# Four graph layers on one core: node indices kept in SBUF, node phases written out step by step, their stores issued from ScalarE's queue

## The diff under test

The constants, the edge indices and n0 become one phase, `front_phase`, in which VectorE does the small pieces between the steps of n0. It no longer makes the node's own row of layer 0; it stores the turned x (`x_cols`) in its place, and n1 loads that and multiplies it by the ninth matrix itself, into PSUM. `make_bounds` leaves `nidx` and `ninv` in SBUF instead of storing them, and the indirect transfers and DVE read them there. The node phases are written out whole (`run_flat`), with constant offsets and without the loop. Loads stay with SP, three steps ahead and without waits for stores; stores go to ACT's queue, three steps behind. In n2, n3 and n4 gathers run two steps ahead, not one; in n1 and n5 none.

```diff
...
@@ -78,6 +78,15 @@
     edge(range(ring * last, count - min(offset for _, offset in stages)))
 
 
+def run_flat(count, ring, stages):
+
+
+    for m in range(-max(offset for _, offset in stages), count - min(offset for _, offset in stages)):
+        for stage, offset in stages:
+            if 0 <= m + offset < count:
+                stage(Step(0, m + offset, ring))
+
...
-def make_constants(K):
+def front_phase(K, table0, x_cols):
...
+            half = RELS0 // 2
+            sp.dma_start(K.w0[:, 0:half * P].rearrange("i (r o) -> i r o", o=P),
+                         io["w0"][0:half].rearrange("r i o -> i r o")).then_inc(w_loaded, 16)
+            sp.dma_start(K.b0[:, :], io["b0"].rearrange("r o -> (r o)").partition_broadcast(P)).then_inc(w_loaded, 16)
+
+            def load(s):
+                if s.n >= R:
+                    sp.wait_ge(flat, s.n - R + 1)
+                sp.dma_start(x[s.k][:, :, :], io["x"][s.n * B:(s.n + 1) * B, :]
+                             .rearrange("(t p) f -> p t f", p=P)).then_inc(s_ld[s.k], 16)
+
+            def store(s):
+                sp.wait_ge(flipped, s.n + 1)
+                sp.dma_start(x_cols[:, s.n * B:(s.n + 1) * B], xt[s.k][:, :]).then_inc(s_xt[s.k], 16)
+                sp.wait_ge(made, T * (s.n + 1))
+                sp.dma_start(table0[s.n * B * RELS0:(s.n + 1) * B * RELS0, :]
+                             .rearrange("(t p r) f -> p t (r f)", p=P, r=RELS0),
+                             h[s.k][:, :, :]).then_inc(s_st[s.k], 16)
+
+            run_flat(N, R, [(load, 2), (store, -1)])
+            for k in range(R):
+                sp.wait_ge(s_st[k], 16 * in_slot(k))
+                sp.wait_ge(s_xt[k], 16 * in_slot(k))
+
+        @block.scalar
+        def _(act):
+            half = RELS0 // 2
+
...
+            def flip(s):
+                act.wait_ge(flat, s.n + 1)
+                if s.n >= R:
+                    act.wait_ge(product, T * (s.n - R + 1))
+                    act.wait_ge(s_xt[s.k], 16 * s.turn)
+                act.activation(xt[s.k][:, :], pt[s.n % 2][:, :], ACT.Copy).then_inc(flipped, 1)
+
+            def put_tables(s):
+                if s.n == 10:
+                    act.wait_ge(i_made, 1)
+                    act.dma_start(K.idx0, rel8[:, :]).then_inc(stored, 16)
+                    act.dma_start(K.idx3, rel32[:, :]).then_inc(stored, 16)
+                if s.n == 17:
+                    act.wait_ge(i_made, 2)
+                    for a, b in ((keep, K.keep), (cap, K.cap), (relb, K.rel)):
+                        act.dma_start(b.rearrange("(p j) -> p j", p=P), a[:, :]).then_inc(stored, 16)
+
+            run_flat(N, R, [(flip, 0), (put_tables, 0)])
+            act.wait_ge(stored, 16 * 5)
...
+            def turn(s):
+                if s.n >= 2:
+                    pe.wait_ge(flipped, s.n - 1)
+                pe.wait_ge(s_ld[s.k], 16 * (s.turn + 1))
+                for j in range(T):
+                    ins = pe.transpose(pt[s.n % 2][:, j * P:(j + 1) * P], x[s.k][:, j, :], K.ident[:, :])
+                ins.then_inc(flat, 1)
+
+            def multiply(s):
+                pe.wait_ge(flipped, s.n + 1)
+                for j in range(T):
+                    tile = s.n * T + j
+                    pe.wait_ge(made, max(tile - 1, 0))
+                    for half in range(2):
+                        ins = pe.matmul(pm[2 * (j % 2) + half][:, :], xt[s.k][:, j * P:(j + 1) * P],
+                                        K.w0[:, half * B:(half + 1) * B], start=True, stop=True)
+                    ins.then_inc(product, 1)
+
...
+            def make(s):
+                if s.n >= R:
+                    dve.wait_ge(s_st[s.k], 16 * s.turn)
+                for j in range(T):
+                    dve.wait_ge(product, s.n * T + j + 1)
+                    for half in range(2):
+                        at = slice(half * B, (half + 1) * B)
+                        ins = dve.tensor_tensor(h[s.k][:, j, at], pm[2 * (j % 2) + half][:, :], K.b0[:, at], ALU.add)
+                    ins.then_inc(made, 1)
+
...
+            def extra(s):
+                if s.n in between:
+                    between[s.n]()
+
             dve.memset(K.filler[:, :], -HUGE)
...
-            dve.wait_ge(chain, 6)
-            dve.tensor_scalar(K.rules[:, :], K.rules[:, :], float(P) ** -0.5, None, ALU.mult)
-
...
     NTN = K.NTN
-    K.node_idx = K.dram("node_idx", (NTN // T, P, T, 2), I32)
-    K.node_inv = K.dram("node_inv", (NTN // T, P, T, 2))
+    K.nidx = sb(K.ctx, "nidx", [P, NTN, 2], I32)
+    K.ninv = sb(K.ctx, "ninv", [P, NTN, 2])
+    nidx, ninv = K.nidx, K.ninv
     cnt = K.count
     with ExitStack() as t:
         names = ("tot", "running", "ones_n", "upto", "before", "end", "start", "has", "shift", "shift_if",
...
-        @block.sync
-        def _(sp):
-            sp.wait_ge(made, 2)
-            for a, b in ((nidx, K.node_idx), (ninv, K.node_inv)):
-                sp.dma_start(b.rearrange("s p t a -> p s t a"),
-                             a[:, :, :].rearrange("p (s t) a -> p s t a", t=T)).then_inc(stored, 16)
-            sp.wait_ge(stored, 16 * 2)
 
         @block.gpsimd
...
-            dve.tensor_tensor(ninv[:, :, 1], inverse[:, :], has[:, :], ALU.mult).then_inc(made, 1)
+            dve.tensor_tensor(nidx[:, :, 1], shift_if[:, :], node_f[:, :], ALU.add)
+            dve.tensor_tensor(ninv[:, :, 1], inverse[:, :], has[:, :], ALU.mult)
 
 
...
             def load(s):
 
-                hold(sp, free, varied[NORMS - 1] if NORMS else fresh, done(s, R))
-                if makes:
-                    hold(sp, free, turned, done(s, R))
-                if gathers:
-                    hold(sp, free, s_rows[s.k], 16 * T * s.turn)
-                    if scatters:
-                        hold(sp, free, s_sc[s.k], 16 * T * s.turn)
-                    sp.dma_start(ids[s.k][:, :, :], K.node_idx[bass.ds(s.n, 1), :, :, :]
-                                 .rearrange("o p t a -> (o p) t a")).then_inc(s_ld[s.k], 16)
-                    sp.dma_start(inv[s.k][:, :, :], K.node_inv[bass.ds(s.n, 1), :, :, :]
-                                 .rearrange("o p t a -> (o p) t a")).then_inc(s_ld[s.k], 16)
+                hold(sp, free, varied[NORMS - 1] if NORMS else projected, done(s, R) if NORMS else halves(s, R))
+                if kind == "max":
+                    hold(sp, free, owned, done(s, R))
+                    sp.dma_start(xin[s.k][:, :], self_in[:, s.n * B:(s.n + 1) * B]).then_inc(s_ld[s.k], 16)
                 if kind == "lse":
-                    hold(sp, free, projected, halves(s, R))
-                    sp.dma_start(xt[s.k][:, :], xt_in[:, bass.ds(s.n * B, B)]).then_inc(s_ld[s.k], 16)
+                    sp.dma_start(xt[s.k][:, :], xt_in[:, s.n * B:(s.n + 1) * B]).then_inc(s_ld[s.k], 16)
                 else:
                     sp.dma_start(x[s.k][:, :, :], rows_of(x_in, s)).then_inc(s_ld[s.k], 16)
-                if kind == "max":
-                    sp.dma_start(own[s.k][:, :, :], rows_of(self_in, s)).then_inc(s_ld[s.k], 16)
-
-            def store(s):
-                if kind != "start":
-                    hold(sp, free, fresh, done(s))
-                    sp.dma_start(rows_of(x_out, s), xn[s.k][:, :, :]).then_inc(s_st[s.k], 16)
-                if kind == "gat":
-                    hold(sp, free, flipped, done(s))
-                    sp.dma_start(xt_out[:, bass.ds(s.n * B, B)], xt[s.k][:, :]).then_inc(s_st[s.k], 16)
-                if makes:
-                    hold(sp, free, made, tiles(s))
-                if kind == "start":
-                    sp.dma_start(table[bass.ds(s.n * B * RELS0, B * RELS0), :]
-                                 .rearrange("(t p r) f -> p t (r f)", p=P, r=RELS0),
-                                 h[s.k][:, :, 0:RELS0 * P]).then_inc(s_st[s.k], 16)
-                    sp.dma_start(rows_of(self_out, s), h[s.k][:, :, RELS0 * P:]).then_inc(s_st[s.k], 16)
-                elif makes:
-                    sp.dma_start(rows_of(table, s), h[s.k][:, :, 0:P]).then_inc(s_st[s.k], 16)
-
-            if kind == "start":
-                run(sp, N, R, [(load, 2), (store, -1)])
-            else:
-                run(sp, N, R, ([(store, -3 if kind == "mix" else -2)] if n_st else []) + [(load, 2)])
-            if n_st:
-                for k in range(R):
-                    sp.wait_ge(s_st[k], 16 * n_st * in_slot(k))
+
+            run_flat(N, R, [(load, 3)])
             if kind == "gat":
 
                 rest = [(n, r) for n in range(K.EP // RING // B, K.NTN) for r in range(2 * RELS_NODE, RELS, RELS_EDGE)]
...
         @block.gpsimd
         def _(pool):
             def gather(s):
-                pool.wait_ge(s_ld[s.k], 16 * n_ld * (s.turn + 1))
                 pool.wait_ge(varied[0] if NORMS else fresh, done(s, R))
-                pool.sem_inc(issued, 1)
                 for j in range(T):
                     pool.indirect_dma_start(rows[s.k][:, j, :], None, rows_in,
```

(183 more changed lines are left out.)

141 lines of the change are left out of this document (77 added, 64 removed).

## What the kernel has to compute

```python
def layer0(x):   # 8 relations, maximum over the edges of a node
    hw = einsum('ni,rio->rno', x, weight)             # 9 matrices: 8 relations and the node's own
    agg = segment_max(hw[rel, src] + bias[rel], dst)  # 0 where a node has no edge
    return relu(hw[-1] + agg + bias[-1])
def layer1(x):   # mean over the edges
    return relu(segment_sum((x @ W.T + b)[src], dst) / maximum(count, 1))
def layer2(x):   # attention with 4 heads, softmax over the edges of a node
    ...
def layer3(x):   # 32 relations, softmax of key and query scores over (relation, dst), layer norm at the end
    ...
    proj = einsum('nd,rdo->nro', x, W_r)
    out = segment_sum(proj[src, edge_type] * attn_mean, dst) + bias
    return relu(norm(out) * gamma + beta)
x = norm(x + layer0(x))
x = norm(x + layer1(x))
x = norm(x + layer2(x))
x = norm(x + layer3(x))
```

## Baseline

| what | before |
|---|---|
| time, median of 3 runs (lowest to highest) | 12984.08 us (12981.1 to 12986.02) |
| profiled execution: time, span | 12992.79 us, 12991.1 us |
| busy: PE, PE weight loads | 7628.8 us (59%), 4867.1 us (37%) |
| busy: DVE, ACT, POOL | 8654.7 us (67%), 4821.4 us (37%), 8849.8 us (68%) |
| granted TensorE clock, mean | 0.756 of full speed |
| moved by DMA | 2543.08 MB, mean 196 GB/s |
| stores of the n0 phase | 25 of 2048 KB (table0), 25 of 256 KB (self0) |
| stores of `table_rel` by n3 and n4 | 200 of 512 KB |

### One profiled run, no edit

One profiled execution on the slowest core, in us unless ns is written; L12 is line 12 of the kernel. 1 busy time (PEld: TensorE's weight loads), 2 busy tenths in 40 slices (PEclk: granted clock), 3 DMA queues, 4 the chain that ended last, 5 costly groups with the idle time before them and its releaser, 6 DMA issues. The chain is left out here.

```text
span 12991.1 us, 179578 instructions
## 1 busy us (share of the span) xinstructions
PE 7628.8 (59%) x32597; PEld 4867.1 (37%) x32597; DVE 8654.7 (67%) x12301; ACT 4821.4 (37%) x9290; POOL 8849.8 (68%) x8654
## 2 busy tenths in 40 slices
PE   6444444433333336666666667888888875666662
PEld 3333333333333224444444433444444423444441
DVE  5555554422222239999999946999999926677767
ACT  0111111211111115555555535666666642333333
POOL 1777776677777658888888745555555566777775
PEclk9555555555555558888888889999999987788876
DMA  7555555666666535555555568888888878899985
GB/s 255 132 131 132 132 132 125 180 184 184 184 184 184 141 87 138 139 139 138 140 138 139 131 214 254 281 282 282 281 282 280 282 268 235 246 259 255 256 254 149
DMA packets 3139828, 2543.08 MB, mean 196 GB/s; under 512 B 599380, under 2 KB 2750680, under 8 KB 3139736
## 3 DMA queue, kind: packets, MB, share of 16 engines
q1 hardware_dynamic: 1685048, 1038.24, 28.7%
q10 hardware_dynamic: 1176576, 930.34, 21.6%
q0 software_dynamic: 278112, 573.54, 18.2%
HBM read 1371.79 MB, written 1169.10 MB: 196 GB/s over the span
## 5 line engine op out<-in xcount | busy, mean ns | idle before, releaser
L560 POOL DMA_INDIRECT e_g<-table,e_ix x6272 | 6575.3, 1048 | 2762.6 <-issue 1805.5
L580 PE MATMUL e_pg<-ident,e_g 128*128 128x128 f32 x7840 | 1716.6, 358 | 3067.8 <-DMA e_g<-table,e_ix 2299.8
L883 ACT ACTIVATE e_out<-e_po 128x512 f32<-128x512 f32 x1960 | 1159.2, 591 | 3608.9 <-PE e_po L620 3503.9
L580 PEld LDWEIGHTS e_pg<-ident,e_g 128*128 128x128 f32 x7840 | 1147.1, 180 | 3568.6 <-issue 1771.1
L560 POOL DMA_INDIRECT e_g<-table_rel,e_ix x1568 | 1479.5, 944 | 570.5 <-issue 443.9
L620 PE MATMUL e_po<-ident,e_o 128*128 128x128 f32 x7840 | 1613.4, 344 | 17.2 <-ACT e_out L886 7.2
L620 PEld LDWEIGHTS e_po<-ident,e_o 128*128 128x128 f32 x7840 | 1284.5, 185 | 530.3 <-issue 491.3
L768 DVE TENSOR_TENSOR_SCAN e_o<-e_keepr,e_o,e_pg 128x512 f32<-128x512 bf16 x392 | 501.6, 1280 | 1465.4 <-PE e_pg L580 1465.4
L768 DVE TENSOR_TENSOR_SCAN e_o<-e_capr,e_o,e_pg 128x512 f32<-128x512 bf16 x392 | 501.8, 1280 | 982.9 <-PE e_pg L580 944.4
L591 PE MATMUL e_pf<-ident,e_first 128*128 128x128 f32 x4704 | 839.5, 308 | 420.3 <-DVE e_spread L671 380.3
L601 PE MATMUL e_ps<-e_gs,left 128*128 128x512 f32 x784 | 515.9, 745 | 901.2 <-DVE e_spread L671 897.7
(11 more groups left out here) (185 smaller groups left out, 14027.6 us busy)
## 6 DMA issues: line engine op xcount, KB each, us to landing
rows<-e_out ACTq DMA_DIRECT2D x1176, 256.0 KB
e_first<-first_rows SPq DMA_DIRECT2D x1176, 256.0 KB
e_capr<-cap SPq DMA_DIRECT2D x1568, 128.0 KB
rows_rel<-e_out ACTq DMA_DIRECT2D x392, 512.0 KB
rows_gat<-e_out ACTq DMA_DIRECT2D x392, 264.0 KB
table_rel<-n_wide ACTq DMA_DIRECT2D x200, 512.0 KB
e_g<-table,e_ix POOLq DMA_INDIRECT x6272
e_keepr<-keep SPq DMA_DIRECT2D x784, 128.0 KB
```

Source lines behind the costliest of these rows:

```text
L560: pool.indirect_dma_start(g[s.k][:, j, :], None, table, bass.IndirectOffsetOnAxis(ix[s.k][:, j:j + 1], 0)).then_inc(s_g[s.k], 16)
L580: ins = pe.transpose(bank[:, j * P:(j + 1) * P], g[s.k][:, j, :], K.ident[:, :])
L883: ins = act.activation(out[s.k][:, :, 0:P], po[0][:, :].rearrange("p (t f) -> p t f", f=P), ACT.Copy)
```

## Timing with the edit

Change in run time: -0.97%.

The changed kernel takes 12859.87 us (median of 4 runs, 12845.18 to 12865.8) against 12983.06 us: a ratio of 0.9903, with a 95% interval of 0.9886 to 0.992. That is 123 us faster, where 303 us were forecast.

The account below looks back on a forecast made before the run. Step time in the front and five node phases was taken to count, with n2 and n3 waiting on gathers; 110 + 80 + 10 + 45 + 30 + 15 = 290 us gave 12,694, stated as 12,680 us (12,580 to 12,790).

Parts of the forecast that it names:

- Front, 45 us: In front, constants and indices run beside the transposes, which began at 60.0 us; 45 us go, table0's 2 MB store setting the pace.
- Heads of the phases, 30 us: At the head of each of five phases, a gather's 6.0 us wait for its loads is saved once: 30 us.
- n4, 10 us: In n4, a step of 10.0 us with 3,072 KB is already close to DMA's rate, so only 10 us go.
- n2, 110 us: In n2, gathers no longer wait for loads queued behind stores; 4.6 us go from each of 24 steps, 110 us.
- The estimate of 10.5 us for GpSimd's eight transfers: In n2, what is left of a step: eight indirect transfers of about 1.0 us plus some issue time, 10.5 us.
- n3, 80 us: In n3, the same loop is cut and a step of 15.3 us falls to about 12 us; 24 x 3.3 = 80 us go.
- DMA's rate, 11.2 to 12 us a step: In n3, moving 3,592 KB a step at n0's rate (2,560 KB in 8.0 us) takes 11.2 us, say 12.
- n1 and n5, 15 us for both: In n1 and n5, paced by VectorE and GpSimd, 15 us go together; n1's added products fall on an idle TensorE.
- its way to a slower kernel: Straight-line code and ScalarE's stores stall all 125 steps by 3.5 us, 440 us, ending near 13,130 us; slower 0.03.

## Afterwards

### Why the prediction missed

The forecast was 12,680 us (12,580 to 12,790); it came to 12,860, shorter as forecast, but by 123 us only. It failed in two places, the next limit of n3 and the cost of n1's added products; its reason for n2 was wrong too, though the gain came. By its terms:

- **Front, 45 us for running the constants and indices beside n0: right.** The first transposes started at 8.5 us in place of 60.0, and the front with n0 became 48.9 us shorter.
- **Heads of the phases, 30 us for one wait of 6.0 us saved in each of five: right in the sum.** From the last eviction of an edge pass to the first addition of the node phase (in n4, to the first gather) the five phases saved 26.2 us together, but 9.4 of it in n1, which has the bounds phase in it, and 3.3 to 4.8 in each of the others.
- **n4, 10 us, as it was already close to DMA's rate: right.** Its gathers, first to last, took 236.4 us in place of 250.8, and the phase became 12.4 us shorter.
- **n2, 110 us: too small, with a wrong reason.** The steps gave 138 us. The estimate of 10.5 us for GpSimd's eight transfers was good: they follow each other in 10.2 us in the last 19 steps. But it was taken from a mean of 15.1 us that holds the quick first steps; the last 19 had lasted 16.5 us each. The forecast put the slow step down to loads queued behind stores. With n2's loads queued behind its stores again, and gathers waiting for them, the step stayed at 9.64 us. What held it was the ring of index buffers: the scatter of a step reads the indices that its gather read, so a load into that buffer waited until the scatter had landed, the next gather waited for the load, and on GpSimd's queue that gather stood right behind the scatter. Scatter, load and gather ran one after another, and GpSimd waited 6.6 us a step for the load (152.0 us in 23 steps). With this wait put back (and the gather waiting for the load, one step ahead), n2 took 368.0 us in place of 271.8. The waits of SyncE's queue in the trace of the kernel before name the scatter (274.4 us in n2); the forecast looked at GpSimd's waits alone and stopped at the load.
- **n3, 80 us: failed.** The step did lose the same wait (SyncE had waited 260.5 us for scatters in n3), and the forecast put DMA's rate, 11.2 to 12 us a step, as its next limit. In this sum it left out where the stores went. ScalarE evicts eight projections a step and then makes the flip from which TensorE's next products start; issuing three stores there takes 3.5 us (0.68 + 1.49 + 1.33 us), and TensorE waits for it. Its eight products right behind then took 3.78 us and not 1.99, and its granted clock was 0.81 over these steps. In this chain a step lasted 15.36 us, as long as before, and the phase's end, from the last addition on, became 22 us longer. With the stores issued from SyncE, three steps behind as well, the step is 10.70 us (11.3 in the last 19), the clock 0.99, and n3 takes 313.7 us, not 443.7; 18 of the 22 us at the end are gone too. The rate was thus a fair estimate of the next limit: in those steps DMA moved 326 GB/s with its engines busy for 0.95 of the time. VectorE's wait for the table's store, 50.4 us in 300 us of n3, was no part of the cost: issued one step earlier from ScalarE, the stores took that wait away and left the step at 15.66 us. The Trainium skill (DMA: Bandwidth & Descriptors, Issuing engines are not separate DMA queues) says that issuing from several engines only saves the sequencer the time of starting the transfers, which is usually small beside the transfer itself. The trace agrees that the issuing time is what moves; in n3 it counted all the same, 3.5 us of a step of 15.4, because it stood on ScalarE's queue ahead of the flip.
- **n1 and n5, 15 us for both: failed in n1, and 1.4 us in n5's steps.** The forecast put n1's added products at nothing, because TensorE was idle there. n1's steps became 67.5 us longer (9.17 us in place of 6.36): with eight products added to a step TensorE was busy for 184.9 of 200 us, at a granted clock of 0.50. Before the change the clock was 0.50 too, but TensorE was busy only 67.0 of 135 us. With the same number of products, but the four bias products taken over all 128 rows (identity times the bias that stands in every partition) and not over one row, the clock was 0.96, the step 5.14 us and n1 with bounds took 161.0 us in place of 257.6, less than the 198.1 us before the change. Leaving the bias products out gave 167.1 us at a mean clock of 0.80. The loss in n1 is therefore the low clock that goes with the one-row products, not their number. The Trainium skill (TensorE: Matmul & The Clock Gate, Part 1) gives two levels of this clock, 1.2 and 2.4 GHz. The trace agrees as far as it goes: 0.50 of full speed is the lower, and a product of 128 columns took 421 ns there and 275 ns in the stretch at 0.96.

Main cause of the outcome: keeping the indices in SBUF cut the chain of scatter, load and gather (n2, -137.6 us; 96.2 us return with that wait), the merged front gave 48.9 us, and two new limits held back the rest: ScalarE's issuing of stores in n3 (130.0 us with them moved) and the low clock in n1 (96.6 us with full-height bias products). The two were not tried together.

The forecast had named the first of these limits, but only as its way to a slower kernel: straight-line code and stores issued by ScalarE stall every step by 3.5 us. In n3 the stores did cost 3.5 us a step ahead of the flip; that the figures match is chance, as the forecast worked its own out from no row. As a stall of every step it found no support: n5's steps, also written out and with their stores on ScalarE, took 168.9 us in place of 170.3, and n2's became shorter. Not settled is the untouched pass e4, 13.6 us shorter. In the seven traces with the change, none of which touches it, it lasted 2033.3 to 2046.1 us, against 2056.5 in the one trace without; nothing here isolates the cause.

### What to carry to other kernels

Follow a wait to its end: a gather that waits for a load is explained only when the load's own queue has been read, and an index buffer shared by a gather and a later scatter ties the two together. Stores issued from a computing engine cost that engine their issuing time at the place where they stand (here 3.5 us a step on ScalarE, ahead of the flip that TensorE needed), so look at what starts right behind them. A mean step can hold quick first steps; take a saving from the steps at full pace. When work is added to an engine that seems idle, price it at the clock that the stage is granted (n1 had 0.50 before the change already), and test a cause with a run that holds everything else, as equal numbers of products did here.

### What was not expected of the hardware

TensorE ran n1 at a granted clock of 0.50 while busy 184.9 of 200 us with four full-height and four one-row products in each step beside its transposes and the step's own products; with all of full height it was granted 0.96 while busy 80.6 of 110 us. What about the one-row products goes with the low clock was not tested further. A store's issue also took longer in n3 than the same store before, on either queue: of the stores of x, xt and the table the medians were 0.41, 0.37 and 0.37 us on SyncE before, 0.87, 1.41 and 1.12 us on ScalarE after, and 0.72, 0.71 and 1.10 us back on SyncE with a step of 10.7 us. On SyncE no computation stood behind them. Why the issue takes longer was not tested.
